# A state-space scan with its products with C divided anew between VectorE and GpSimd, and GpSimd's norm reduced to the power

### What is the reference?

```python
h = relu(adj @ x @ gcn_w + gcn_b)
h = (h - mean(h)) * rsqrt(var(h) + EPS) * ln_g + ln_b
xz = h @ w_in                      # xc, z
u = silu(causal_conv4(xc) + conv_b)
dbc = u @ w_xp                     # dt (8), B (16), C (16)
dt = softplus(dbc[:, :8] @ w_dt + b_dt)
# for every channel and each of 16 states, over 4096 rows:
#   state = exp(dt * A) * state + dt * B * u;   ys += state * C
y = (ys + u * D_skip) * silu(z)
x = layernorm(x + y @ w_out)
```

### Which lines change?

In the last three chunks state 10 moves from GpSimd to VectorE. GpSimd multiplies both halves of a state by C in one operation of 2 x 512 columns, once both have been kept; the buffers are laid out so that the halves are adjacent. Of a norm GpSimd keeps the power alone: VectorE negates the mean and adds EPS in two operations on 128 x 4, and ScalarE multiplies the bias by the scale in four operations on 128 x 1 and waits for them before it applies the norm. Forty-eight of the adjacency products of the third chunk, which stood at four places in the first chunk's turns, now stand ahead of the loop.

```diff
-            z2_pairs = [[cut(CH) for _ in range(NH)] for _ in range(4)]
+            wide = [cut(NH * CH) for _ in range(4)]
...
+            wide += [xs2[:, i * CH:(i + NH) * CH] for i in (2, 6)]
+            wide = [w.rearrange("p (h t) -> p h t", h=NH) for w in wide]
+            w_pairs = [[w[:, h, :] for h in range(NH)] for w in wide]
...
             def is_pool(t):
 
-                return t % S in POOL_C
+                return t % S in (POOL_C if t // S < NC - 3 else POOL_LATE)
...
                 elif step == "hn":
                     act.wait_ge(m["hrstd"], k + 1)
+                    for q in range(4):
+                        last = nc.scalar.activation(hnb[:, q:q + 1], hnb[:, q:q + 1], ACT.Identity, scale=mst[:, 1, q:q + 1])
+                    last.then_inc(m["hnb_rdy"], 1)
+                    act.wait_ge(m["hnb_rdy"], k + 1)
...
             def act_out(act, c):
                 act.wait_ge(m["orstd"], c + 1)
                 for q in range(4):
+                    last = nc.scalar.activation(onb[:, q:q + 1], onb[:, q:q + 1], ACT.Identity, scale=mst[:, 3, q:q + 1])
+                last.then_inc(m["onb_rdy"], 1)
+                act.wait_ge(m["onb_rdy"], c + 1)
+                for q in range(4):
...
-            def pool_norm(pool, k, mv4, nb, i, ready, powered, done):
+            def pool_power(pool, k, i, ready, done):
 
                 pool.wait_ge(ready, k + 1)
-                nc.gpsimd.tensor_tensor(mst[:, i, :], mv4[:, :, 1], lnc[:, 0, :], ALU.add).then_inc(powered, 1)
-                nc.gpsimd.tensor_tensor(nb[:, :], mv4[:, :, 0], lnc[:, 1, :], ALU.mult).then_inc(powered, 1)
-                pool.wait_ge(powered, 3 * k + 2)
-                nc.gpsimd.tensor_tensor(mst[:, i + 1, :], mst[:, i, :], neg_half[:, 0:4], ALU.pow).then_inc(powered, 1)
-                pool.wait_ge(powered, 3 * k + 3)
-                nc.gpsimd.tensor_tensor(nb[:, :], nb[:, :], mst[:, i + 1, :], ALU.mult).then_inc(done, 1)
+                nc.gpsimd.tensor_tensor(mst[:, i + 1, :], mst[:, i, :], neg_half[:, 0:4], ALU.pow).then_inc(done, 1)
...
-                    for h in range(NH):
-                        pool.wait_ge(m["kept"], NH * s + h + 1)
-                        w = w_pairs[pair(s)][h]
-                        nc.gpsimd.tensor_tensor(w, w, cs_[s % BUFS], ALU.mult).then_inc(m["prod_p"], 1)
-
-            def bn_of(seq, buf, i, mv4, ready):
+                    pool.wait_ge(m["kept"], NH * s + NH)
+                    w = wide[pair(s)]
+                    nc.gpsimd.tensor_tensor(w, w, cs_[s % BUFS].unsqueeze(1).broadcast_to([P, NH, CH]), ALU.mult)\
+                        .then_inc(m["prod_p"], NH)
+
+            def bn_of(seq, buf, i, mv4, nb, row, ready):
 
                 for q in range(4):
                     seq(nc.vector.bn_stats(bn[:, i + q, :], buf[:, q * D:(q + 1) * D]))
...
+                    seq(nc.vector.bn_aggr(mv4[:, q, :], bn[:, i + q, :]))
+                nc.vector.tensor_scalar(nb[:, :], mv4[:, :, 0], -1.0, None, ALU.mult)
+                nc.vector.tensor_scalar(mst[:, row, :], mv4[:, :, 1], EPS, None, ALU.add).then_inc(ready, 1)
...
                     for k, step in [s for t in range(-4, 0) for s in steps(PE_STEPS, t)]:
                         pe_prep(pe, k, step)
+                    pe_ax(pe, 2, 48, 96)
                     for t in range(TN):
...
                         for step, ahead, lo, hi in AX_PARTS:
-                            if n == step and c + ahead < NC and (c + ahead > 2 or lo >= 48):
+                            if n == step and c + ahead < NC and c + ahead > 2:
                                 pe_ax(pe, c + ahead, lo, hi)
...
         POOL_C = (1, 3, 4, 6, 8, 10, 11, 13)
+        POOL_LATE = (1, 3, 4, 6, 8, 11, 13)
```

More of the change, by code:

```diff
@@ L1237, in build @@
                  "prod_v prod_p summed yz_rdy o_ps o_read ovar orstd o_rdy o_out osb_free A_rdy "
-                 "x_out x_back cw_in wk_rdy stage_rdy bc_out sp_p sp_a zs_rdy bias_rdy hpow opow lnc_rdy").split()
+                 "x_out x_back cw_in wk_rdy stage_rdy bc_out sp_p sp_a zs_rdy bias_rdy hnb_rdy onb_rdy").split()
         m = {n: sem("m_" + n) for n in names}
@@ L1531, in fast_mamba @@
             wink = cut(K * DI).rearrange("p (k d) -> p k d", k=K)
-            z2_pairs = [[cut(CH) for _ in range(NH)] for _ in range(4)]
-            cwb = [z2_pairs[0][0], z2_pairs[0][1]]
-            cw_all = z2f[:, at[0] - 8 * CH:at[0] - 6 * CH].rearrange("p (d k) -> p d k", k=K)
+            wide = [cut(NH * CH) for _ in range(4)]
+            cw_all = wide[0].rearrange("p (d k) -> p d k", k=K)
             first = [xs2[:, i * CH:(i + 1) * CH] for i in range(8)]
-            w_pairs = z2_pairs + [first[2:4], first[6:8]]
+            wide += [xs2[:, i * CH:(i + NH) * CH] for i in (2, 6)]
+            wide = [w.rearrange("p (h t) -> p h t", h=NH) for w in wide]
+            w_pairs = [[w[:, h, :] for h in range(NH)] for w in wide]
             residual = first[4:6]
@@ L1843, in dve_prep @@
                     dve.wait_ge(m["h_rdy"], k + 1)
-                    bn_of(seq, hbuf, 0, mvs, m["hvar"])
+                    bn_of(seq, hbuf, 0, mvs, hnb, 0, m["hvar"])
                 elif step == "a":
@@ L1892, in dve_out @@
                 dve.wait_ge(m["o_read"], c + 1)
-                bn_of(seq, osb, 4, omv4, m["ovar"])
+                bn_of(seq, osb, 4, omv4, onb, 2, m["ovar"])
             out_c = out.rearrange("(c q p) d -> c p q d", q=4, p=P)
@@ L2022, in _ @@
                 def _(pool):
[L2023 to L2026, removed]
+                    pool_power(pool, 0, 0, m["hvar"], m["hrstd"])
                     pool_dtu(pool, 0)
@@ L2031, in _ @@
                         if n == 0 and c + 1 < NC:
-                            pool_norm(pool, c + 1, mvs, hnb, 0, m["hvar"], m["hpow"], m["hrstd"])
+                            pool_power(pool, c + 1, 0, m["hvar"], m["hrstd"])
                         if n == 15 and c + 1 < NC:
@@ L2035, in _ @@
                         if n == 14 and c:
-                            pool_norm(pool, c - 1, omv4, onb, 2, m["ovar"], m["opow"], m["orstd"])
-                    pool_norm(pool, NC - 1, omv4, onb, 2, m["ovar"], m["opow"], m["orstd"])
+                            pool_power(pool, c - 1, 2, m["ovar"], m["orstd"])
+                    pool_power(pool, NC - 1, 2, m["ovar"], m["orstd"])
                 @block.vector
```

### Where does the old version spend its time?

How to read it: one execution, slowest core, us unless ns; L and a number is a source line. 1 busy time by engine, 2 the same in 40 slices (tenths; PEclk the granted TensorE clock), 3 DMA queues, 4 the chain that set the end, 5 groups by cost and what they waited for, 6 DMA issues and landing times.

```text
span 1149.6 us, 14512 instructions
## 1 busy us (share of the span) xinstructions
PE 1011.1 (88%) x4814; PEld 513.8 (45%) x4814; DVE 823.0 (72%) x1408; ACT 590.8 (51%) x1206; POOL 555.0 (48%) x551
## 2 busy tenths in 40 slices
PE   4786789999989999999977899999999999887573
PEld 3454455554445555554433343544444443433231
DVE  4768998992087654443117797898989899898984
ACT  3557777881034111111155657676666767666531
POOL 0000000000021010000019899999999999999993
PEclk9676799999999999999998999999999999998887
DMA  8748888980000000000213344343444344444431
GB/s 279 248 150 291 289 294 290 312 282 1 1 1 10 1 1 1 1 1 1 92 49 100 124 124 157 124 145 118 147 150 139 132 134 142 130 145 132 147 128 47
DMA packets 65680, 145.38 MB, mean 126 GB/s; under 512 B 8889, under 2 KB 13761, under 8 KB 65473
## 3 DMA queue, kind: packets, MB, share of 16 engines
q1 hardware_dynamic: 65600, 144.41, 38.4%
HBM read 139.67 MB, written 4.72 MB: 126 GB/s over the span
## 4 chain that ended last, share of the span: by engine, by line
PE 27%; POOL 11%; issue 8%; DVE 4%; ACT 1%; DVEq 0%; POOLq 0%; ACTq 0%
PE bank L1668 12%; PE bank L906 8%; POOL z L1820 6%; PE bank L1638 3%; POOL z L1828 2%; POOL xs L1820 1%; DVE bank L1867 1%; PE bank L1653 1%; PE bank L1679 1%; PE bank L1644 1%; POOL xs L1828 1%; DVE z L1867 1%; POOL big L1804 1%; DVE z L1874 0%; POOL mst L1794 0%
## 5 line engine op out<-in xcount | busy, mean ns | idle before, releaser
L1668 PE MATMUL bank<-z,ident 128*128 128x512 f32 x368 | 185.6, 638 | 32.6 <-DVE z L1874 25.7
L1820 POOL TENSOR_TENSOR z<-big 128x512 f32<-128x512 f32 x152 | 189.6, 1282 | 0.6 <-PE bank L1668 0.2
L906 PE MATMUL bank<-big,z 128*128 128x512 fp8e4 x768 | 173.3, 379 | 1.0 <-PEq L313 1.0
L525 PE MATMUL bank<-z,big 128*128 128x388 bf16 x1024 | 169.5, 327 | 0.4 <-DVE z L818 0.4
L476 PE MATMUL bank<-big,z 128*128 128x512 fp8e4 x672 | 161.5, 386 | 0.2 <-DVE big L730 0.2
L1778 ACT ACTIVATE bank<-big,alog 128x512 f32<-128x512 f32 x224 | 145.6, 685 | 19.6 <-DVE z L1848 10.7
L580 ACT ACTIVATE z<-z 128x1024 f32<-128x1024 uint32 x128 | 134.7, 1054 | 39.4 <-DVE q_mem L659 39.1
L1867 DVE TENSOR_TENSOR_SCAN bank<-bank,state,z 128x512 f32<-128x512 f32 x94 | 116.5, 1280 | 29.3 <-POOL z L1820 11.7
L730 DVE CAST big<-bank 128x1024 fp8e4<-128x1024 bf16 x96 | 117.1, 1221 | 27.3 <-PE bank L500 26.0
L525 PEld LDWEIGHTS bank<-z,big 128*128 128x128 fp8e4 x1024 | 99.1, 97 | 70.4 <-issue 0.7
L1668 PEld LDWEIGHTS bank<-z,ident 128*128 128x128 f32 x368 | 71.8, 202 | 127.1 <-issue 59.1
(11 more groups left out here) (238 smaller groups left out, 1324.4 us busy)
## 6 DMA issues: line engine op xcount, KB each, us to landing
z<-in_adj_dram SPq DMA_DIRECT2D x128, 512.0 KB, 4.9
big<-bc_rows SPq DMA_DIRECT2D x256, 256.0 KB, 3.5
x_rows<-xs SPq DMA_DIRECT2D x1, 2048.0 KB, 9.0
xs<-x_rows SPq DMA_DIRECT2D x8, 256.0 KB, 3.8
out_dram<-q_mem SPq DMA_DIRECT2D x8, 256.0 KB, 3.2
z<-in_L_gnn_conv_w_dram SPq DMA_DIRECT2D x1, 512.0 KB, 4.4
bc_rows<-big SPq DMA_DIRECT2D x7, 64.0 KB, 3.1
win<-in_L_gnn_w_in_dram SPq DMA_DIRECT2D x1, 256.0 KB, 2.7
```

The lines of the kernel that those rows point to most:

```text
L525: last = nc.tensor.matmul(row_bank(r)[:, 0:ZW], at8[:, r, jb, :], z2[:, jb, 0:ZW], start=(jb == 0), stop=(jb == T - 1))
L906: last = nc.tensor.matmul(l3_bank(k)[:, :], z1[:, jb, part * D:(part + 1) * D], at8[:, 4 * k:4 * k + 4, jb, :], start=(i == 0), stop=(i == ...
L1668: nc.tensor.matmul(Y[h][:, :], ident[:, :], w_pairs[pair(t)][h], start=first_of_chunk(t), stop=last_of_chunk(t)).then_inc(m["summed"], 1)
L1820: nc.gpsimd.tensor_tensor(w_pairs[pair(t)][h], own(c)["dtu"][h], bs[t % BUFS], ALU.mult)\
```

### How fast was the old version?

| | |
|---|---|
| median of three runs | 1149.91 us (1149.82 to 1151.16) |
| the profiled execution | 1151.3 us, span 1149.6 us |
| TensorE matmuls busy | 1011.1 us (88%) |
| VectorE busy | 823.0 us (72%) |
| ScalarE busy | 590.8 us (51%) |
| GpSimd busy | 555.0 us (48%) |

### What did the forecast say?

TensorE and GpSimd together were taken to bound the second to sixth chunks, GpSimd alone the last two. Savings of 5.5, 2, 0.2 three times, 1, 3.5 and 3.7 us, less 0.3, gave about -16: 1134 us, range 1127 to 1142.

### Faster or slower?

Slower: a run takes 1.2% more time than it did.

The kernel became slower: 1164.54 us median (1157.43 to 1170.00, five runs) against 1150.49 (1149.82 to 1151.16) for the kernel before, a ratio of 1.0117 with a 95% interval of 1.0076 to 1.0158. The forecast was 1134.

The account below looks back on a forecast made before the run.

Parts of the forecast that it names:

- Norm, GpSimd saves 1.2 us per chunk: GpSimd, each chunk: a norm holds it 1.66 us, the power alone about 1.05, so two norms save 1.2 us.
- +0.3 at the end: Last norm, at the kernel's end: its four tiny ScalarE operations add 0.3 us.
- Joined products save 0.1 each: GpSimd, each chunk: eight joined products save perhaps 0.1 us each.
- First chunk -5.5, second -2: First chunk: moved adjacency products end GpSimd's 3.52 us wait; with other waits and lighter GpSimd work, -5.5 us; second, -2.
- Third to fifth -0.2 each: Third to fifth chunks: only 0.2 us less each, as TensorE keeps about 65.8 us.
- Sixth to eighth -8.2 together: Late chunks: sixth -1 us; seventh -3.5, GpSimd 4.4 lighter but VectorE about 60.5 with waits; eighth -3.7.
- The way named for the slower side: Joined-product wait and ScalarE scaling each chunk add 1 us on TensorE's queue, VectorE sets late chunks: about 1153 us; slower 0.03.

### Why was the prediction wrong?

**The main cause.** The time rose by 14 us because the norm's small operations were put on VectorE and ScalarE in a stretch where the two of them had hardly any time to spare; made 3 us longer, that stretch took over the pace of the chunk from TensorE. With the norm alone put back on GpSimd, the rest of the change kept, the kernel took 1150.90 us instead of 1164.54, and a middle chunk 66.53 us instead of 68.52; with that norm alone added to the kernel before (1150.64 us beside it), 1167.66 us.

That accounts for the loss, 13.6 of the 30.5 us between the forecast and the measured time. The other 17 are a gain that did not come: with the norm put back, the joined products, the late division (state 10 on VectorE in the last three chunks) and the moved adjacency products together took 1150.90 us against 1150.64, no difference, where the forecast had most of its 16 us from them.

**The step that failed** is the one that took the norm's operations off GpSimd as a saving of 1.2 us per chunk and put their price on VectorE and ScalarE at nothing, except 0.3 us at the very end. It rests on reading the limit from busy times: TensorE 65.06 and GpSimd 64.50 of 66 us, VectorE 58.90. For TensorE the reading was right: the chain that ended last in the middle chunks before is about 87% TensorE's. But a second chain, nearly as long, ran beside it. VectorE is idle in part of a chunk and cannot be late in the rest. At the turn of a chunk its softplus steps, the output norm, the next norm, the gate and the scans follow one another with ScalarE in between, and GpSimd can't multiply state 1 until they are through. Before, that stretch took 31.87 us and at its end GpSimd was only about 0.4 us behind it: the first half's scan ended at 882.27 us, its last column was copied by 882.49, and GpSimd reached its product at 882.88. After, it took 34.84 us. The lighter GpSimd arrived early and waited, 3.17 and 1.81 us at two places of each middle chunk, where it had waited 1.11 us and nothing before. TensorE has about 10% of the chain left.

**Point by point.**

- *Norm, GpSimd saves 1.2 us per chunk; its price elsewhere was put at nothing except +0.3 at the end.* The saving came (the next work starts 0.97 us after the power's start, where the four operations held GpSimd 1.66). The price was missed: VectorE's first small operation took 1.89 us beside GpSimd's work instead of 0.17, and ScalarE's four took 0.85 us ahead of the relu. With VectorE's two back on GpSimd the middle chunk fell by 1.12 us, with ScalarE's back as well by 0.87 more. The end, put at +0.3, was 0.86 us longer, but 0.65 of that remained with the norm back on GpSimd, so the norm's share is about 0.2 in these single executions; in the end of the slower kernel the 16 output matmuls took 2.74 us instead of 2.05, at a granted clock of 0.64 instead of 0.78 from the last scans on.
- *Joined products save 0.1 each, eight to a chunk.* They save 0.14 each, but make GpSimd wait for the second half: with the norm back, the middle chunk was 0.54 us longer than before, with 0.94 us of waiting at state 1. Beside the new norm it was only 0.16.
- *First chunk -5.5, second -2 (without a term of its own).* The first gave -3.95, the second +1.03. The 48 products fitted into TensorE's idle time as forecast, in 10.52 us where 10.7 were expected. With the adjacency products moved alone the first gave -3.00 and the second +0.51: the 3.52 us wait went, but one of 0.97 remained in its place. The median of that kernel was 1149.92 us against 1150.64, no difference that its interval shows.
- *Third to fifth -0.2 each, because TensorE keeps 65.8 us.* They became 2.5 us longer; TensorE was busy 65.47 of 68.52 us and no longer held them.
- *Sixth to eighth -8.2 together.* They came out at +3.69, +2.45 and +0.36. The late division did help, by 3.1 us in the medians: with eight states again in the late chunks the kernel took 1167.63 us. But it cost 1.5 us in the sixth chunk and returned 2.6 and 2.3 in the seventh and eighth.
- *The way named for the slower side* was near: ScalarE's scaling ahead of other work and the joined product's wait for both halves. It put them on TensorE's queue and at 1 us per chunk, 1153 us in all; they lay on the VectorE stretch, and with the held operation made 2.5 us.

**What the held operation is.** Here VectorE's operation on 128 x 4 floats in SBUF took 0.17 us with GpSimd still and, at the output norm of five chunks, 1.86 to 1.89 us with GpSimd working, ending within 0.05 us of GpSimd's end; written with two tensor inputs in SBUF, it took 1.85. The Trainium skill, "SBUF — State Buffer", section "Who interferes with whom", says that VectorE in a 2-port mode (which tensor_scalar can enter), or with two SBUF inputs against a GpSimd instruction that reads SBUF, contends with GpSimd for a shared pair of ports: "Whoever issues first gets the shared pair for the whole instruction". The traces agree with that in both forms, and also in those that were not held: the batch statistics with one input (0.18 and 0.29 us) and the products with one operand in PSUM. One thing differs: mostly VectorE was not let in after the one instruction. In the four traces with the operation on VectorE it was held past the end of a GpSimd instruction 24 times, each time until GpSimd ran out of work. Twice it was let in at the first such end though GpSimd went straight on: after 0.47 us in the kernel before with the new norm alone, after 1.26 us in the form with two tensor inputs. What decides between the two stays open. That the loser waits for a port was read from these coincidences; no run here sees the port itself.

About 2 us of the 14 in the medians are not in the traced executions, compared from the loop on (12.03), and the stretch ahead of the loop differs by 6.4 us between them, all of it from code that is the same in both. That was not followed.

### What carries over to other kernels?

VectorE was busy 89% of a middle chunk (58.90 of 66 us), and 3 us more on its stretch made it the pacemaker. Before giving such an engine work, follow the chain through a whole period and note how early the engine that you relieve will arrive at its next wait. A tiny tensor_scalar or tensor_tensor of VectorE wholly in SBUF was not small here beside a GpSimd that hardly rests (0.17 us became 1.89); the batch statistics, and products with an operand in PSUM, were not held. Joining two operations saves their start-up, but also makes the first half wait for the second.

### What did the runs show of the hardware that was not expected?

- In 24 cases VectorE's held operation waited not for one GpSimd instruction but for the end of an unbroken row of them: 1.89 us through two (it came 0.62 us into the first), 4.16 us through a joined product and a pair behind it, 4.45 us through four operations in the kernel before with the new norm alone. In two cases it was let in after one. In each of the 24 GpSimd came to rest only because its next instruction needed VectorE's result.
- A GpSimd product on 2 x 512 columns with one operand repeated takes 2.31 us from start to start, two on 512 columns 2.45.
- What a hold costs depends on when the operation comes: the same small operation is held 2.47 us with split products and 1.89 with joined ones, as it meets GpSimd's pair 0.06 us after its start in the one and 0.62 us in the other.
